# Fewer weight casts beside attention, fourteen between expert rounds, and x stored by blocks

### What is the reference?

```python
x = x + attn(layernorm(x))        # x: (2, 4096, 2048); heads of 64
x = x + ffn(layernorm(x))

# ffn, for each of the 8192 tokens
logits = x @ router_w
expert_idx = argmax(logits, -1)
xs = x * sigmoid(max(logits, -1))[:, None]
for e in range(8):
    xe = where(expert_idx == e, xs, 0)
    h = silu(xe @ gate_w[e]) * (xe @ up_w[e])
    out += where(expert_idx == e, h @ down_w[e], 0)
shared = silu(x @ shared_gate_w) * (x @ shared_up_w) @ shared_down_w
return out + shared
```

### What does the change do?

There are 13 fewer casts up to the end of attention: 5 and 4 by turns beside the first fourteen pairs, then 2 and 0, where there were 5 beside fifteen pairs and 3 at the last. The shared expert has 7 instead of 5. Fourteen more are issued in the gate-up rounds, one behind each round's last load. In all there are 94 instead of 91; 30 instead of 27 are gate-up blocks. x is laid out on the host so that each of the 128 partitions reads one contiguous row for a block, and the second x block is issued ahead of the value weights. TensorE's 23 registers of weight addresses are loaded one or two at a time ahead of the blocks of round one.

```diff
-CAST_PAIR = 5
-CAST_LAST = 3
-CAST_SHARED = (1, 4, 7, 10, 13)
-N_CAST = sum(CAST_KEYS.values()) + CAST_PAIR * (NPAIR - 1) + CAST_LAST + len(CAST_SHARED)
+CAST_PAIR = [5, 4] * 7 + [2, 0]
+CAST_SHARED = (2, 4, 6, 8, 10, 12, 14)
+CAST_ROUND = range(1, NC1 - 1)
+N_BEFORE = sum(CAST_KEYS.values()) + sum(CAST_PAIR) + len(CAST_SHARED)
+N_CAST = N_BEFORE + len(CAST_ROUND)
...
-        self.d_xbt = din("xbt", [D, T], F32)
-        self.d_xot = din("xot", [D, NT], F32)
+        self.d_xbt = din("xbt", [NBLK, 128, NDC * BT], F32)
+        self.d_xot = din("xot", [2, 128, NDC * BT], F32)
...
         if n == 1:
             e.dma_start(out=m.wk_sb.rearrange("p (c m) -> p c m", c=NDC), in_=m.d_wk).then_inc(S["wk"], 16)
+        if n >= 3:
+
+            e.wait_ge(S["vp"], 4 * (n - 2))
+        src = m.d_xbt[n] if n < NBLK else m.d_xot[n - NBLK]
+        e.dma_start(out=m.xring[(n + 1) % 3], in_=src).then_inc(S[f"x{(n + 1) % 3}"], 16)
+        if n == 1:
             e.dma_start(out=m.wv_sb.rearrange("p (c m) -> p c m", c=NDC), in_=m.d_wv).then_inc(S["wv"], 16)
-        if n >= 3:
-
-            e.wait_ge(S["vp"], 4 * (n - 2))
-        src = m.d_xbt[:, n * BT:(n + 1) * BT] if n < NBLK else m.d_xot[:, (n - NBLK) * BT:(n - NBLK + 1) * BT]
-        e.dma_start(out=m.xring[(n + 1) % 3].rearrange("p (c t) -> p c t", c=NDC),
-                    in_=src.rearrange("(c p) t -> p c t", p=128)).then_inc(S[f"x{(n + 1) % 3}"], 16)
...
-        for j in range(count):
+        for j in range(CAST_PAIR[pair]):
             e.wait_ge(S["sc"], 48 * pair + 8 * j + 1)
             cast()
...
     load_wo(e, m, S, 1, 0, NDC, "wo1")
-    casts_beside(NPAIR - 1, CAST_LAST)
...
-    e.wait_ge(S["cast0"], 16 * ((N_CAST + 1) // 2))
-    e.wait_ge(S["cast1"], 16 * (N_CAST // 2))
+    e.wait_ge(S["cast0"], 16 * ((N_BEFORE + 1) // 2))
+    e.wait_ge(S["cast1"], 16 * (N_BEFORE // 2))
...
+        if cc + 1 == NC1:
+
+            e.wait_ge(S["cast0"], 16 * ((N_CAST + 1) // 2))
+            e.wait_ge(S["cast1"], 16 * (N_CAST // 2))
         if cc + 1 < NC1 + NC2:
             load(cc + 1, 0)
+        if cc in CAST_ROUND:
+            cast()
...
-    place = []
-    for b in range(NSB):
-        r = e.alloc_register(f"place{b}")
-        e.reg_load(r, m.eblk[0:1, b:b + 1])
-        place.append(r)
-
+    place = [e.alloc_register(f"place{b}") for b in range(NSB)]
...
-    odd = []
-    for b in range(NE):
-        r = e.alloc_register(f"odd{b}")
-        e.reg_load(r, m.eblk[0:1, 16 + b:17 + b])
-        odd.append(r)
+    odd = [e.alloc_register(f"odd{b}") for b in range(NE)]
...
+            if cc == 0:
+                e.reg_load(place[b], m.eblk[0:1, b:b + 1])
+                if b >= 7:
+                    e.reg_load(odd[b - 7], m.eblk[0:1, 9 + b:10 + b])
```

More of the change, by code:

```diff
@@ L274, in gp_program @@
             e.dma_start(out=m.wk_sb.rearrange("p (c m) -> p c m", c=NDC), in_=m.d_wk).then_inc(S["wk"], 16)
-            e.dma_start(out=m.wv_sb.rearrange("p (c m) -> p c m", c=NDC), in_=m.d_wv).then_inc(S["wv"], 16)
         if n >= 3:
             e.wait_ge(S["vp"], 4 * (n - 2))
-        src = m.d_xbt[:, n * BT:(n + 1) * BT] if n < NBLK else m.d_xot[:, (n - NBLK) * BT:(n - NBLK + 1) * BT]
-        e.dma_start(out=m.xring[(n + 1) % 3].rearrange("p (c t) -> p c t", c=NDC),
-                    in_=src.rearrange("(c p) t -> p c t", p=128)).then_inc(S[f"x{(n + 1) % 3}"], 16)
+        src = m.d_xbt[n] if n < NBLK else m.d_xot[n - NBLK]
+        e.dma_start(out=m.xring[(n + 1) % 3], in_=src).then_inc(S[f"x{(n + 1) % 3}"], 16)
+        if n == 1:
+            e.dma_start(out=m.wv_sb.rearrange("p (c m) -> p c m", c=NDC), in_=m.d_wv).then_inc(S["wv"], 16)
         for j in range(CAST_KEYS.get(n, 0)):
@@ L284, in gp_program, with casts_beside @@
     e.dma_start(out=m.rw_sb, in_=m.d_rw).then_inc(S["rwl"], 16)
-    def casts_beside(pair, count):
-        for j in range(count):
+    def casts_beside(pair):
+        for j in range(CAST_PAIR[pair]):
             e.wait_ge(S["sc"], 48 * pair + 8 * j + 1)
@@ L304, in gp_program @@
         if pair >= 2:
-            casts_beside(pair - 2, CAST_PAIR)
-    casts_beside(NPAIR - 2, CAST_PAIR)
+            casts_beside(pair - 2)
+    casts_beside(NPAIR - 2)
     e.wait_ge(S["qp"], 2 * NPAIR - 1)
@@ L1327 @@
         b, jj = c // 4, c % 4
-        xbt = np.ascontiguousarray(x[b].T)
-        xot = np.ascontiguousarray(x[b, jj::4, :].T)
+        xbt = np.ascontiguousarray(x[b].T.reshape(16, 128, NBLK, BT).transpose(2, 1, 0, 3)).reshape(NBLK, 128, -1)
+        xot = np.ascontiguousarray(x[b, jj::4, :].T.reshape(16, 128, 2, BT).transpose(2, 1, 0, 3)).reshape(2, 128, -1)
         own = np.arange(NT) * 4 + jj
```

### Where does the old version spend its time?

How to read it: one execution, slowest core, us unless ns; L and a number is a source line. 1 busy time by engine, 2 the same in 40 slices (tenths; PEclk the granted TensorE clock), 3 DMA queues, 4 the chain that set the end, 5 groups by cost and what they waited for, 6 DMA issues and landing times.

```text
span 2905.8 us, 45337 instructions; the slowest of 8 cores (2883.7 to 2905.8 us)
## 1 busy us (share of the span) xinstructions
PE 2309.9 (79%) x14050; PEld 1268.7 (44%) x14050; DVE 929.7 (32%) x1566; ACT 973.5 (34%) x1385; POOL 269.7 (9%) x432
## 2 busy tenths in 40 slices
PE   1999979999985888469969997676867677797785
PEld 0444423333221222134434686554655555575563
DVE  5666645765653565325201121010101101000000
ACT  1333358988875787212111101111111111111110
POOL 0000000000000000000201100010100000013322
PEclk8999989999987998789989999788788878899887
DMA  9477569999999999974787797889888988889996
GB/s 139 64 109 109 80 76 117 111 113 114 113 117 122 113 115 111 151 179 136 116 140 138 169 229 146 161 157 190 148 174 163 173 163 165 179 295 317 320 323 224
DMA packets 113475, 456.21 MB, mean 157 GB/s; under 512 B 13712, under 2 KB 68624, under 8 KB 79888
## 3 DMA queue, kind: packets, MB, share of 16 engines
q0 software_dynamic: 65056, 380.18, 78.1%
q1 hardware_dynamic: 48208, 73.12, 7.9%
HBM read 676.62 MB, written 140.53 MB: 281 GB/s over the span
## 4 chain that ended last, share of the span: by engine, by line
DMA 48%; PE 40%; issue 5%; another core or an unknown queue 3%; POOL 2%; ACT 2%; DVE 1%; POOLq 0%; ACTq 0%; DVEq 0%; SPq 0%
DMA cast_dram<-wdn_l 18%; DMA places<-wgu_l 17%; PE ps_w L511 15%; PE ps_w L776 13%; DMA places<-cast_dram 4%; DMA cast_dram<-wgu_l 4%; PE ps_v L511 4%; PE ps_k L511 2%; POOL yg L416 2%; DMA wqslab<-wq_l 1%; DMA xrow<-xln_dram,slot_sb 1%; PE ps_ssq L511 1%; DMA xown<-xbt 1%; PE ps_sum L511 1%
## 5 line engine op out<-in xcount | busy, mean ns | idle before, releaser
L776 PE MATMUL ps_w<-places,xsT 128*128 x3840 | 562.6, 302 | 217.8 <-DMA places<-wgu_l 196.8
L877 ACT ACTIVATE pslot<-ps_sc,consts_sb 128x1024 bf16<-128x1024 f32 (+15 forms) x768 | 617.6, 854 | 151.9 <-PE ps_sc L511 136.6
L776 PEld LDWEIGHTS ps_w<-places,xsT 128*128 128x128 bf16 x3840 | 406.2, 106 | 355.2 <-issue 247.2
L956 ACT ACTIVATE sl<-ps_w,slot_sb 128x128 f32<-128x128 f32 x240 | 88.2, 367 | 766.5 <-PE ps_w L776 766.5
L1212 DVE SCALAR_TENSOR_TENSOR h<-ps_w,slot_sb,sl 128x128 bf16<-128x128 f32 x240 | 84.1, 351 | 716.4 <-ACT sl L956 716.4
L776 PE MATMUL ps_w<-places,hT 128*128 x1920 | 260.0, 290 | 64.0 <-issue 30.5
L511 PE MATMUL ps_sc<-qslot,k_sb 64*128 64x512 bf16 (+15 forms) x1536 | 258.3, 330 | 28.5 <-ACT pslot L877 23.0
L511 PE MATMUL ps_ca<-pslot,v_sb 128*128 128x512 bf16 (+15 forms) x768 | 249.0, 328 | 27.0 <-DVE pslot L1097 24.8
L511 PE MATMUL ps_q<-xown,wqslab 128*128 128x512 bf16 x512 | 201.4, 404 | 65.1 <-DMA wqslab<-wq_l 54.1
L776 PEld LDWEIGHTS ps_w<-places,hT 128*128 128x128 bf16 x1920 | 197.9, 103 | 126.0 <-issue 79.4
L511 PE MATMUL ps_cb<-pslot,v_sb 128*128 128x512 bf16 (+15 forms) x768 | 242.7, 320 | 0.0
(11 more groups left out here) (131 smaller groups left out, 2046.9 us busy)
## 6 DMA issues: line engine op xcount, KB each, us to landing
places<-wgu_l POOLq DMA_DIRECT2D x101, 1024.0 KB, 25.6
places<-cast_dram POOLq DMA_DIRECT2D x91, 1024.0 KB, 20.6
cast_dram<-wdn_l POOLq DMA_DIRECT2D x64, 1024.0 KB, 19.4
cast_dram<-wgu_l POOLq DMA_DIRECT2D x27, 1024.0 KB, 18.9
places<-sgu_l POOLq DMA_DIRECT2D x16, 1024.0 KB, 23.3
yc_dram<-yst SPq DMA_DIRECT2D x24, 640.0 KB, 21.8
xown<-xbt POOLq DMA_DIRECT2D x5, 2048.0 KB, 24.0
wqslab<-wq_l POOLq DMA_DIRECT2D x16, 512.0 KB, 21.3
```

What stands on the lines that cost most here:

```text
L776: t = e.add_instruction(mybir.InstMatmult(name=e.bass.get_next_instruction_name(), ins=[w, x], outs=[out], start_tensor_calc=c == 0, stop_ ...
L877: e.activation(m.pslot[n_ex % NP].rearrange("p (h q) -> p h q", h=2)[:, :, lo:512], m.ps_sc[n_ex % 2].rearrange("p (h q) -> p h q", h=2)[: ...
L956: e.activation(m.sl[n % 4], m.ps_w[n % 4][:, 0:128], AF.Silu, scale=score[:, 2 * b + 1:2 * b + 2]).then_inc(S["es"], 1)
```

### What were the times without the change?

| what | value |
|---|---|
| median of 3 runs | 2893.04 us (2882.21 to 2931.3) |
| the profiled execution's own time | 2907.35 us |
| its span, slowest core | 2905.8 us |
| spans of the cores | 2883.7 to 2905.8 us |
| mean granted TensorE clock of the cores | 0.888 to 0.902 of full |
| TensorE matmuls busy | 2309.9 us (79%) |
| ScalarE busy | 973.5 us (34%) |
| VectorE busy | 929.7 us (32%) |
| software DMA queue's packets | 78.1% of 16 engines' span |
| chain that ended last | DMA 48%, TensorE 40%, issue 5% |
| load of 1024 KB, float32 source (101) | 25.6 us from issue to landing |
| load of 1024 KB, cast source (91) | 20.6 us |
| cast of a down block (64) | 19.4 us |

### What did the forecast say?

The prediction took the core's one software DMA queue as the bound where the change acts (share 1.00 in attention, 0.87 in gate-up rounds); -30 - 90 + 40 - 3 - 5 = -88 us gave 2805 us, 8 times in 10 between 2755 and 2858.

### Faster or slower?

The edit saved 2.4% of the run time.

The kernel after takes 2820.2 us (median of 3 runs, 2817.73 to 2821.74) against 2893.04 us. The ratio is 0.9761, with a 95% interval of 0.9731 to 0.9791: 2.4% faster. Its profiled execution took 2817.73 us and has a span of 2816.2 us on the slowest core; that of before lies 14 us above its own median, so differences of the two traces (about 90 us) are larger than those of the medians (73 us). Some runs of every kernel here are several per cent longer because the cores of one die (or both) show a lower granted clock; all ratios leave such runs out, and where most runs of a kernel were of that kind its ratio and its fastest run are given instead of its median.

What follows compares the result with a forecast made beforehand.

Steps and rivals of the forecast that it cites:

- Attention, -90 us: In attention, thirteen fewer casts free 120 us of queue; TensorE's weight waits cap the gain at 115 us, 90 taken.
- Start, -30 us: At the start, x laid out by blocks saves about 15 us on the first block and about as much on the second.
- Rounds, +40 us for fourteen casts: In gate-up rounds, a 9.2 us cast fills the queue's 6.6 us gap, then lengthens each of 14 rounds by 2.6 us or more.
- -3 us for three more cast blocks: In the gate-up rounds, three more blocks come already cast, saving 3 us.
- Address loads, -5 us: Weight address loads spread over round one save 5 us.
- The strongest way to the other side: Casts between rounds hold next loads, 130 us over 14 rounds; attention gains only 60 us; time about 2925 us.

### Why was the prediction right or wrong?

The forecast was 2805 us, range 2755 to 2858, faster by over 2% as the likeliest case; 2820.2 us came out. The direction, the range and the main mechanism were right; that the sum came near is partly luck, as the start gained almost nothing where 30 us were forecast, and attention 20 to 30 us more than forecast.

The main cause of the measured outcome is that the core's one software DMA queue was overfull in attention, and thirteen casts fewer let it keep up. With the new places of the casts alone the kernel took 2820.29 us, the same as the whole change; with all the rest alone it took 2894.71 us (before: 2893.04). Before, TensorE waited 54.1 us for query weights and 61.5 us for output weights on core 3; after, 3.4 and 11.0 us. Against the kernel with all the rest and the old casts, whose trace has no such excess over its median as that of before, the output product ends 109 us earlier, the shared expert and its surroundings take 3 us more, the gate-up rounds 32 us more and the down rounds 1 us less: together about 76 us in the traces, and 75 us in the medians.

**Attention, -90 us: right mechanism, too small.** The step took 90 of the 115 us of waits, because ScalarE and TensorE looked busy enough to hold the rest. On core 3 101 of them went, and the output product ended, as a median of the cores, 121 us earlier than in the trace of before, 109 us earlier than in that of the kernel with the old casts and all the rest of the change (1357.8 against 1248.5 us). The granted clock rose as well, from 0.92 to 0.98 of full between 455 us and the end of attention, with TensorE idle for less of it; part of the gain may be that, and no run separates it. The pace can be read from the times at which GpSimd issued the query weights on core 3, nine issues and so eight pairs apart, before

```profile
435.83 0.56 POOL L296 DMA_DIRECT2D wqslab<-wq_l  x1
...
849.43 0.56 POOL L296 DMA_DIRECT2D wqslab<-wq_l  x1
```

and after:

```profile
434.97 0.56 POOL L297 DMA_DIRECT2D wqslab<-wq_l  x1
...
806.09 0.56 POOL L297 DMA_DIRECT2D wqslab<-wq_l  x1
```

With five casts a pair went by in 51.7 us on average, with the DMA share at 1.00; with five and four by turns in 46.4 us, with hardly a wait for query weights. (An estimate made before the experiments put five casts and the query weights at 48.7 us of queue; the traces show 51 to 52.) Putting back only seven casts, half a one per pair (five beside each of fourteen pairs, instead of five and four by turns), brought back the whole wait for query weights, 57.5 us as a median of the cores, and not the one for output weights (10.8 us). Putting back only the six casts of the last two pairs did the reverse: 53.0 us for output weights and 6.3 us for query weights. Each made the kernel about 30 us slower, after some 15 to 20 us that its fewer round casts gave back. The two more casts beside the shared expert hid, as forecast: from the end of the output product to the first expert block it took 390.8 us, and 392.9 before.

**Start, -30 us: wrong.** The step said that x by whole rows lands sooner, that the second block comes ahead of the value weights, and that the start is shorter by both. The first half was right in kind: on core 3 the first block landed after 18.35 us instead of 30.86 (the step had 12.7 us at most, from loads of the gate-up rounds; that price was too low) and TensorE took up the second at 45.4 us instead of 72.1. But the first value product came at 92.2 us instead of 93.8, a gain of 1.6 us. What failed is the assumption that only loads of the same queue stood in the way. The first keys also need two rotary tables of 128 KB, loaded by SyncE's queue behind seven small constants, and those now landed at about 69 and 72 us. With the new layout and load order but the old casts they landed as late; with the new casts but the old layout and order they landed 10 to 14 us after issue on core 3, and in the kernel before 11 and 15 us, so no wait in its profile named them. It is thus the layout or the order of the x loads that holds them up; that it is the large rows is argued, not shown. With the tables four places further ahead the value product started at 70.9 us and the kernel took 2800.49 us: about 20 of the 30 us were there to be had.

**Rounds, +40 us for fourteen casts and -3 us for three more cast blocks: the sum right, the parts too small.** Gate-up grew by 33.6 us, where the two terms make 37. As forecast, the idle 13% of the queue did absorb most of each cast (9.2 us of queue by itself), but a cast still cost 3.75 us instead of 2.6: without the fourteen, gate-up took 774.0 us instead of 826.5, 52.5 us less. The three more cast blocks had been priced at 1 us each; the rounds took 20.6 us less with 30 of them than with 27 (774.0 and 794.6 us), and the down rounds took 3.3 us more for each block loaded from float32. At 3.3 us each three would give 10 us; why the gate-up rounds gave 20 is open. So the casts between rounds don't pay: 52.5 us spent for 46.4 us. Without them, their blocks loaded from float32, the kernel took 2810.42 us, 10 us less than with them. The gain of the change is in what it took out of attention, not in where it put it.

**Address loads, -5 us: not resolved.** They moved rather than went. TensorE by time, before (start us, length us, idle before in brackets):

```profile
1765.03 6.97 PE L776 MATMUL ps_w<-places,xsT 128*128 x48 [7.95 <-issue]
```

and after, in round one:

```profile
1643.92 2.04 PE L773 MATMUL ps_w<-places,xsT 128*128 x16 [1.43 <-DVE stg L1201]
...
1670.64 2.01 PE L773 MATMUL ps_w<-places,xsT 128*128 x16 [0.72 <-issue]
...
1673.58 2.02 PE L773 MATMUL ps_w<-places,xsT 128*128 x16 [0.75 <-issue]
```

The block of idle time ahead of the first expert block is gone, and each block of round one now has 0.3 to 0.9 us of it: 40.7 us from the first block to the first of round two, against 32.6. Where round two then waits for loads anyway, a few us of it come back. The kernel with everything but the casts measured no gain (ratio 0.999 to 1.0038), so whatever it is, it is below what can be seen.

**The strongest way to the other side** (a cast holds the next round's loads for all of its 9.2 us, 130 us in all) didn't come: 52.5 us.

### What carries over to other kernels?

Ahead-of-time work on a shared queue is free only up to the queue's pace beside each stage: compare the time that the queue takes for a step's transfers with the time that the step takes when nothing waits for them (51.7 against 46.4 us here). Near that line half a cast per step decides over fifty microseconds of waits, and work in front of the loads that a stage's end needs is a cost of its own. Before work is moved into a stage's idle share, compare what it costs there with what it saves later (here 3.75 us against 3.3 us each). And when a load is made faster or moved ahead, list everything that its consumer needs, the small transfers on other queues too; order those first.

### What did the runs show of the hardware?

Small transfers of one queue can be held up for tens of us while another queue brings large rows. Transfers by issue, with KB of each and us from issue to landing, in the kernel after, up to 60 us:

```profile
ck_sb<-crepk SPq DMA_DIRECT2D x1, 128.0 KB, 64.2
sk_sb<-srepk SPq DMA_DIRECT2D x1, 128.0 KB, 66.1
...
rt_sb<-rotT SPq DMA_DIRECT2D x1, 32.0 KB, 18.2
identb_sb<-identb SPq DMA_DIRECT2D x1, 32.0 KB, 30.6
ltri_sb<-ltri SPq DMA_DIRECT2D x1, 32.0 KB, 43.4
```

In the kernel before the same three constants took 3.1, 3.5 and 8.5 us. They went from a few us to a ladder with steps of some 12.5 us, for 8 KB as for 32 KB (the 8 KB one behind them: 55.5 us), while x went from pieces of 512 elements to rows of 8192; all packets of the core fell from 113,475 to 94,419. The two tables of 128 KB at the end of the ladder landed within 3 us of the constant ahead of them; issued four places earlier, they landed 31.2 and 42.8 us after issue on core 3, a step apart. The Trainium skill, page "DMA: Bandwidth & Descriptors", section "Queues, rings and completion order", says that each DMA engine goes round between the queues it has work for and changes only at packet boundaries. The trace agrees in kind: with large pieces in one queue the transfers of the other come late, one step after another. The 12.5 us of a step are measured here only. The runs show the effect of the tables' place in the queue (20 us), and that of the new layout of x together with its new place in the order of loads (on core 3 the later table landed 66.0 us after issue with them and the old casts, 14.3 us without them and with the new casts); the two were not tried apart, and that a turn is what a step consists of is argued, not shown.

A load that reads float32 costs the queue more than one that reads bfloat16, though both write the same 1 MB: in the down rounds, replacing fourteen cast sources by float32 sources took 46.4 us more, 3.3 us each. Such a load reads twice as much and converts as well; the runs don't separate the two.
